# Opening of a fused mixture and router kernel: order of the first router product and late matrices, and another form of the first z

## The diff under test

The first group's router product is put ahead of three late matrices; one of these comes between its halves, one after it, one between z and the logits, and the other four after the logits. The first z is a product of the copied halves with a stacked identity (two 64x64 identities on top of each other), which adds the halves; ScalarE copies its 512 columns straight into place. GpSimd adds halves only for the later groups.

```diff
@@ GpSimd
-                pool.wait_ge(z_halves_kept, g + 1)
-                pool.tensor_tensor(z_sb, z_sb, z_halves[:, :, 1, :], ALU.add).then_inc(z_kept, 1)
+                if g >= 1:
+                    pool.wait_ge(z_halves_kept, g)
+                    pool.tensor_tensor(z_sb, z_sb, z_halves[:, :, 1, :], ALU.add).then_inc(z_kept, 1)
@@ ScalarE
                 act.wait_ge(z_done, g + 1)
-                if g >= 1:
-                    act.wait_ge(logits_done, g)
+                act.wait_ge(logits_done, g)
...
-            for s in range(1, 4):
+            keep_late(1)
+            keep_zp(0)
+            keep_late(2)
+            act.wait_ge(z_done, 1)
+            nc.scalar.activation(z_sb, z_ps[:, 0:NE * GT].rearrange("p (t e) -> p t e", t=GT), ACT.Copy).then_inc(z_kept, 1)
+            for s in range(3, 6):
                 keep_late(s)
-            keep_zp(0)
-            keep_z(0)
-            keep_late(4)
-            keep_late(5)
             exponentials(0)
-            keep_late(6)
-            keep_late(7)
+            for s in range(6, GS):
+                keep_late(s)
@@ TensorE
-            for s in range(1, 4):
-                make_late(s)
             pe.wait_ge(rT4_kept, 2)
             make_half(0, 0)
+            make_late(1)
             make_half(0, 1)
-            make_late(4)
-            make_z(0)
-            make_late(5)
+            make_late(2)
+            pe.wait_ge(zp_kept, 1)
+            pe.wait_ge(dve_consts, 2)
+            for t in range(GT):
+                last = nc.tensor.matmul(z_ps[:, NE * t:NE * t + NE], zp_sb[:, t, :], ident_pair[:], start=True, stop=True)
+            last.then_inc(z_done, 1)
+            make_late(3)
             make_logits(0)
-            make_late(6)
-            make_late(7)
+            for s in range(4, GS):
+                make_late(s)
```

## What the kernel has to compute

```python
h = gelu(gelu(cond @ W0 + b0) @ W1 + b1)
att = softmax(h @ W2 + b2)                          # 128 x 8
agg_w = einsum('bk,koi->boi', att, weight[..., 0])  # 128 matrices, 64 x 64
flat = (einsum('boi,bih->boh', agg_w, x) + (att @ bias_k)[:, :, None]).reshape(8192, 1024)
scores = softmax(flat @ router_weight.T + router_bias)
topk_w, topk_idx = top_k(scores, 8)
w_dense = scatter(topk_w, topk_idx)                 # 8192 x 64
out = x + flat * topk_w.sum(-1) + w_dense @ expert_bias
```

## Where the time went without the edit

| | |
|---|---|
| time, median of 2 runs (lowest to highest) | 236.8 us (236.34 to 237.26) |
| profiled execution: time | 239.49 us |
| profiled execution: span | 237.7 us |
| TensorE matmul (PE) busy | 219.7 us, 92% of the span |
| VectorE (DVE) busy | 151.2 us, 64% |
| ScalarE (ACT) busy | 116.0 us, 49% |
| GpSimd (POOL) busy | 33.7 us, 14% |
| chain that ended last | PE 90%, issue 3%, ACT 2%, DMA 2%, DVE 1% |
| granted TensorE clock | 0.999 |

### One profiled run, no edit

The page is one execution under the profiler, slowest core; times in us unless marked ns, Lnnn a source line. Parts: engine busy times, 40 slices in busy tenths (PEclk is TensorE's granted clock), DMA queues, the critical chain, the costliest instruction groups (busy, mean ns, idle before and its releaser), DMA issues.

```text
span 237.7 us, 8045 instructions
## 1 busy us (share of the span) xinstructions
PE 219.7 (92%) x3524; PEld 119.9 (50%) x3524; DVE 151.2 (64%) x431; ACT 116.0 (49%) x127; POOL 33.7 (14%) x34
## 2 busy tenths in 40 slices
PE   3999769799799999999999999999899999999991
PEld 1656537665355455546554445545554665444330
DVE  3493588998962989388928891969537840590002
ACT  2447053154246543664357423761547417667662
POOL 2023024024000330032002400140002302000000
PEclk9999999999999999999999999999999999999999
DMA  6999999209988999899999989899935604476777
GB/s 125 361 417 409 332 380 409 90 15 315 331 251 310 322 396 359 305 321 370 369 312 314 371 324 311 247 386 384 325 156 208 266 31 176 178 288 244 316 288 285
DMA packets 20779, 68.92 MB, mean 290 GB/s; under 512 B 3526, under 2 KB 3912, under 8 KB 20744
## 3 DMA queue, kind: packets, MB, share of 16 engines
q1 hardware_dynamic: 20448, 68.33, 79.6%
q10 hardware_dynamic: 296, 0.07, 0.2%
HBM read 34.84 MB, written 33.55 MB: 288 GB/s over the span
## 4 chain that ended last, share of the span: by engine, by line
PE 90%; issue 3%; ACT 2%; DMA 2%; DVE 1%; ACTq 1%; POOL 1%; DVEq 0%
PE out_ps L531 38%; PE p_ps L481 26%; PE p_ps L531 5%; PE p_ps L506 3%; PE p_ps L491 3%; PE p_ps L497 3%; PE p_ps L548 3%; PE out_ps L533 3%; PE out_ps L559 2%; DMA scores<-in_L_cond_b_dram 2%; PE out_ps L535 1%; PE out_ps L537 1%; ACT zp_sb L234 1%; PE out_ps L591 1%; DVE out_sb L465 1%
## 5 line engine op out<-in xcount | busy, mean ns | idle before, releaser
L531 PE MATMUL out_ps<-x_sb,aT_own 64*64 64x512 f32 x228 | 105.6, 594 | 0.0
L537 PE MATMUL out_ps<-x_sb,aT_own 64*64 64x512 f32 x228 | 105.5, 595 | 0.0
L361 DVE STREAM_TRANSPOSE xT_sb<-x_sb 128x1024 f32<-128x1024 f32 x64 | 74.0, 1213 | 35.0 <-DMA x_sb<-in_x_dram 29.4
L261 ACT ACTIVATE out_sb<-out_ps,out_bias,w_sum 128x1024 f32<-128x1024 f32 (+1 forms) x57 | 65.8, 1192 | 49.8 <-PE out_ps L537 49.4
L535 PE MATMUL out_ps<-experts_sb,sT_sb 64*64 64x512 f32 x192 | 88.9, 597 | 1.1 <-issue 1.1
L533 PE MATMUL out_ps<-experts_sb,sT_sb 64*64 64x512 f32 x192 | 89.1, 598 | 0.0
L481 PE MATMUL p_ps<-xT_sb,rT 32*64 32x256 f32 x2048 | 61.6, 378 | 4.1 <-issue 4.1
L481 PEld LDWEIGHTS p_ps<-xT_sb,rT 32*64 32x64 f32 x2048 | 47.3, 131 | 22.6 <-issue 16.7
L531 PEld LDWEIGHTS out_ps<-x_sb,aT_own 64*64 64x64 f32 x228 | 27.6, 133 | 53.2 <-issue 39.7
L537 PEld LDWEIGHTS out_ps<-x_sb,aT_own 64*64 64x64 f32 x228 | 27.8, 133 | 2.9 <-issue 2.9
L224 POOL TENSOR_TENSOR z_halves<-z_halves 128x512 f32<-128x512 f32 x8 | 10.2, 1278 | 131.1 <-ACT z_halves L242 131.1
(11 more groups left out here) (101 smaller groups left out, 255.0 us busy)
## 6 DMA issues: line engine op xcount, KB each, us to landing
x_sb<-in_x_dram SPq DMA_DIRECT2D x64, 512.0 KB, 6.9
out_dram<-out_sb SPq DMA_DIRECT2D x62, 512.0 KB, 5.0
out_dram<-out_sb SPq DMA_DIRECT2D x4, 256.0 KB, 2.7
experts_sb<-n_L_ffn_expert_bias_dram SPq DMA_DIRECT2D x2, 256.0 KB, 16.7
out_sb<-L_ffn_router_weight_dram SPq DMA_DIRECT2D x1, 256.0 KB, 4.0
out_sb<-in_L_cond_weight_dram SPq DMA_DIRECT2D x2, 128.0 KB
out_sb<-in_cond_dram SPq DMA_DIRECT2D x1, 64.0 KB, 1.9
out_sb<-in_L_cond_W_dram SPq DMA_DIRECT2D x1, 64.0 KB
```

The costliest lines, as they stand in the source:

```text
L261: nc.scalar.activation(out_sb[:, j % OT, cols], out_bank(j)[:, cols], ACT.Identity, bias=out_bias[:, j % KEEP:j % KEEP + 1], scale=w_sum[: ...
L361: last = nc.vector.transpose(xT_sb[:, half, :, t:t + 2, :].rearrange("p c t r -> p t c r"), x_sb[:, j % SLOTS:j % SLOTS + 2, H // 2 * half ...
L531: nc.tensor.matmul(into[low, to_a], aT_own[low, own, :], x_sb[low, s, to_a], start=first, stop=last)
L537: done = nc.tensor.matmul(into[high, to_b], aT_own[high, own, :], x_sb[high, s, to_b], start=first, stop=last)
```

## Expected

The prediction took an engine-alternating chain to bound the kernel where the change acts, and TensorE from about 47 us (92% busy). It summed 236.8 - 0.9 = 235.9 us, between 235.0 and 236.9 us, with chance 0.98 of within 2%.

## Timing with the edit

Change in run time: +0.74%.

The changed kernel is slower: 239.44 us (median of 37 executions, 237.15 to 242.90) against 238.54 us for the kernel before (36 executions, 235.00 to 242.33; the 236.8 us given above was the median of two of them). The ratio is 1.0074, with a 95% interval of 1.0048 to 1.0100, about 1.8 us. This and every later ratio compares undisturbed executions only, so it isn't the quotient of the medians, by which the loss is 0.9 us here, and in a later series with fewer executions there is none (239.92 against 240.97 us).

A forecast was written before the change was run, and what follows sets the result against it.

The forecast's parts named there:

- The first router product: TensorE's opening: with two of three late matrices no longer ahead of it, it begins about 1.4 us earlier than 21.87 us.
- The first logits: Opening: fewer late matrices ahead, no GpSimd addition (1.28 us) and half of ScalarE's copy gone bring them some 3 us earlier.
- The product with the stacked identity: First z on TensorE: this product may cost half a microsecond more than the transposes it replaces.
- VectorE was to cash in only 0.4 us: VectorE's transposes wait for unmoved x loads, so it takes the logits at 36.65 us at best, instead of 37.02 us.
- The second group's product: TensorE after the first logits: it begins at 37.34 us, when banks are freed, instead of 38.29 us; about 0.9 us gained.
- nothing behind it takes it back: After the second group's product begins, TensorE goes on with products and output, so the whole 0.9 us gain reaches the end.
- The strongest way to the other side: Instruction order shifts TensorE's "issue" pauses (1.53 us in the first product); one without slack gives about 237.5 us; no separate chance.
- The level: The whole kernel's starting time of 236.8 us, from which the 0.9 us gain was subtracted.

## Looking back

### Why the prediction was wrong

The prediction was 235.9 us, 0.9 us under before; measured was 1.8 us (0.74%) over before.

**What held.** The first router product was to begin about 1.4 us earlier for two late matrices less ahead of it; it began at 19.04 instead of 21.87 us (1.0 us of this is that execution's earlier opening: its first late matrix stood at 16.93 against 17.91 us). The first logits were said to come some 3 us earlier; they began 3.7 us earlier, at 32.01 us. That is partly luck: the sum counted neither this 1.0 us nor the first product's pause for "issue", which was 1.2 us shorter (0.31 against 1.53 us). The product with the stacked identity took 2.00 us against 1.09 us for the transposes, 0.4 us more than supposed, and this cost nothing. VectorE was to cash in only 0.4 us of all this, because its transposes wait for loads of x: it took the logits at 36.65 us, as forecast, having waited for nothing. The second group's product was forecast for 37.34 us and began at 37.45 us.

**The step that failed** is "nothing behind it takes it back: TensorE goes on with products and output". TensorE did not go on. After 104 matmuls of that product it stood for 2.84 us, where before it had stood for 0.17 us, because the next page of its own instructions had not been fetched (a packet of 16.4 KB, begun at 40.96 us, when TensorE had stood since 40.70 us; before, it had begun at 39.4 us for a need at 41.57 us); after that its granted clock was at half (0.51 from 45 to 47.5 us), which made the rest of the product 1.8 us longer. Against a gain of 0.84 us stand losses of 2.67 and 1.76 us, and the first output products began 3.65 us later in the profiles. The executions as a whole lost 1.8 us; in this one pair of profiles all of it came back later, 2.3 us because the execution of before stood longer further on (1.61, 0.82 and 1.13 us against 0.88 and 0.42 us); the rest is not traced.

**The main cause of the measured outcome** is that TensorE stood for a page of its instructions that was fetched late. It stood in four of four profiles in which it reached the page ahead of that one, among the first logits, just as that page came (2.4 to 2.6 us after its packet began) and the loads ran as before (the changed kernel twice, its new order alone, its new z alone), each time for 2.83 or 2.84 us. With nothing changed but three late matrices put ahead of the logits instead of behind them, the second group's product began at nearly the same time (37.62 us), this stand vanished (one of 1.28 us came a page later), and the kernel took 237.81 us where the changed kernel took 239.92 us on the same chip (0.9965 and 1.0066 of before, with intervals of 0.9913 to 1.0017 and 1.0016 to 1.0117). So the stand, and what hangs on it, agrees in size with the loss.

**The strongest way to the other side** that the prediction named was this mechanism: the pauses for "issue" shift with the order, and one falls where TensorE has no slack, for 237.5 us. It was right in kind and mis-sized: it took one more pause for 1.6 us, where a page that is fetched only on need costs 2.84 us, and it left out the clock. The row with 1.53 us of "issue" and the queue of instructions on the page were in sight; the prediction's sum left such pauses as they were, while in these profiles they came and went with the order of the instructions.

**The level** failed as well: 236.8 us was a median of two executions, and a long series gave 238.54 us. Even the forecast gain would have come out at 237.6 us, above the range of 235.0 to 236.9 us.

**What stays open.** Why the fetch began late is not shown. That its packet queued behind the loads of x is refuted: with the later loads held back and all other queues empty from 32 to 38.9 us, the packet still began only 6.3 us after TensorE had entered the page ahead, while on need it began within 0.4 us under full load. With the loads held the stand was only 0.36 us, though, so the DMA load may still play a part. That a fetch begins late when TensorE enters a page just as that page arrives fits the logits' page in eight profiles, and one of them was forecast by it; at the next page it failed: entered as it came, it was followed by a fetch in time in six profiles, and entered 3.9 us after its packet, by a late one. So it isn't a rule, and why three matrices ahead of the logits took the stand away is open.

How much of the loss is the stand alone and how much the clock isn't settled either. With the new order alone the stand was there, the clock stayed up in the profile, and the time (0.9984 of before, 0.9916 to 1.0051) was not told from before. Six executions of the changed kernel had a mean granted clock of 0.998 or more, where the profiled one with the fall had 0.988; they took 237.15 to 239.95 us, so its times don't hang on the clock alone. How often the kernel before stands at this page isn't known, as it has one profile. And the size of the loss is not firm: 1.8 us by the ratio, 0.9 us by the medians.

### What to carry to other kernels

A gain in an opening is only there once the next long run of short instructions gets through: where TensorE works off 256 instructions in 3.7 us (128 matmuls, each with a weight load, as in a half of the first product), and so comes to a new page of them that soon, ask when the next page is fetched, by looking for idle time before "issue" and for packets on the instruction queue. Work that is ready early and not needed early brings nothing: here the logits were done 3 us ahead of the engine that takes them, and with three matrices moved in front of them the next product began nearly as early and this stand was gone. And take the level from a long series before giving a range of 0.4% either way.

### What the hardware showed that was not expected

- A page of TensorE's instructions that was fetched on need cost 2.83 to 2.84 us of standstill, the same in four profiles, with the DMA engines full; its packet of 16.4 KB took 1.0 to 1.1 us of this.
- At the first four pages that were fetched in each of the eight profiles, TensorE never ran on sooner than 2.3 us after a page's packet had begun, and the next packet never began before TensorE had entered the page ahead of it, but 0.0 to 8.2 us after that. What sets this time is open.
- With such a stand (from 1.9 us after its start to 0.5 us after its end) the granted clock fell from 1.00 to half in three of four profiles (the changed kernel twice, and its new z alone, where the product's 152 matmuls took 7.44 us), and stayed up in one (order alone: 144 matmuls in 4.15 us). Ahead of it TensorE had stood for 0.6 to 1.8 us in the opening as well. The Trainium skill, TensorE: Matmul & The Clock Gate, Part 1: The HAM clock gate, says that the clock hangs on how busy the engine has been; the falls agree with it, and the exception shows that one stand alone doesn't decide it.
